# Cross attention of a decoder layer: two heads in the two halves of the array, keys split after turning

### What is the reference?

```python
q = (lat @ Wq).reshape(b, n, HEADS, DHEAD).transpose(0, 2, 1, 3)
k, v = jnp.split(ctx @ Wkv, 2, axis=-1)
k = apply_rope(k.reshape(b, s, HEADS, DHEAD).transpose(0, 2, 1, 3), cos, sin)
attn = jnp.clip(jnp.einsum('bhnd,bhsd->bhns', q, k) * scale, -11.0, 11.0)
out = jnp.einsum('bhns,bhsd->bhnd', jax.nn.softmax(attn, axis=-1), v)
return out.transpose(0, 2, 1, 3).reshape(b, n, INNER) @ Wo + bo
```

### What was edited?

The sum of the rotated key now has two buffers and is turned as it is, two heads at a time: four transposes for a piece in place of eight. The split happens behind the turning: ScalarE casts the high part out of PSUM, VectorE subtracts it from PSUM for the low part, so that the rows of both tiles are 64 of one head and 64 of the other. Queries are split the same way, in one instruction for both heads, and the DMA copies are gone. Scores are three products for each head (high x high, low x high, high x low) on 64 rows, the two heads in turn, each head in a PSUM bank of its own. The loop goes by double units (one pair of heads, two tiles of context): the two ring buffers of a double unit hold one head each, GpSimd adds those of the first head and VectorE those of the second, and the product with ones takes both sums, so that the adding on VectorE is gone. The ring of probabilities grows from 6 to 8 buffers. The pieces stand at other steps of the plan.

```diff
-S_RING, PROBS = 3, 6
-ADDS = CT // 2 - 1
+JS = CT // 2
+ND = XP * JS
+HPAIRS = XP // 2
+S_RING, PROBS = 3, 8
+ADDS = JS - 1
...
-        for p in range(XP):
-
-            sp.wait_ge(q2lo_done, 2 * p + 2)
-            for a in range(2):
-                mine, other = slice(a * XD, (a + 1) * XD), slice((1 - a) * XD, (2 - a) * XD)
-                sp.dma_start(q2[other, p % 2, a].bitcast(F32), q2[mine, p % 2, a].bitcast(F32)).then_inc(q_dup[p % 2], 16)
...
-            pool.tensor_tensor(key[:], rot_a[:].rearrange("p h a d -> p h (a d)"),
+            if i >= 2:
+                pool.wait_ge(kt_mm, i - 1)
+            pool.tensor_tensor(key[:, i % 2], rot_a[:].rearrange("p h a d -> p h (a d)"),
                                rot_b[:].rearrange("p h a d -> p h (a d)"), ALU.add).then_inc(key_done, 1)
-            pool.wait_ge(key_done, i + 1)
-            pool.wait_ge(khi_done, i + 1)
-            pool.tensor_tensor(key_hl[:, i % 2, :, 1, :], key[:], key_hl[:, i % 2, :, 0, :], ALU.subtract).then_inc(klo_done, 1)
...
-            for c in range(4):
-                mm = pe.transpose(ps[:, turned_bank(i, g), c * P:(c + 1) * P], key_hl[:, i % 2, 4 * g + c].rearrange("p a d -> p (a d)"), ident[:])
+            pe.wait_ge(klo_done, i)
+            for c in range(HPAIRS):
+                mm = pe.transpose(ps[:, turned_bank(i), c * P:(c + 1) * P], key[:, i % 2, 2 * c:2 * c + 2].rearrange("p a d -> p (a d)"), ident[:])
             mm.then_inc(kt_mm, 1)
...
-            for a in range(2):
-                h = 2 * (p % (XP // 2)) + a
-                for part_q in range(2):
-                    mm = pe.matmul(ps[:, u % S_RING, a * NQ:(a + 1) * NQ], k_t[:, h, kt * P:(kt + 1) * P], q2[:, p % 2, a, part_q, :],
-                                   start=(part_q == 0), stop=(part_q == 1))
+            for kk in range(2):
+                keys_at = slice((2 * j + kk) * P, (2 * j + kk + 1) * P)
+                for n, (k_part, part_q) in enumerate(((k_hi, 0), (k_lo, 0), (k_hi, 1))):
+                    for a in range(2):
+                        mine = slice(a * XD, (a + 1) * XD)
+                        mm = pe.matmul(ps[:, (2 * d + a) % S_RING, kk * NQ:(kk + 1) * NQ], k_part[mine, pair, keys_at], q2[mine, p % 2, part_q, :],
+                                       start=(n == 0), stop=(n == 2))
             mm.then_inc(s2_mm, 1)
...
-            src = acc_s[:] if what is None else what
-            for a in range(2):
-                mm = pe.matmul(ps[a * XD:(a + 1) * XD, QD_BANK, NQ:2 * NQ], ones[:], src[:, a * NQ:(a + 1) * NQ], start=first, stop=last)
+            for kk in range(2):
+                for a in range(2):
+                    mm = pe.matmul(ps[a * XD:(a + 1) * XD, QD_BANK, NQ:2 * NQ], ones[:], sources[a][:, kk * NQ:(kk + 1) * NQ],
+                                   start=(first and kk == 0), stop=(last and kk == 1))
...
+        for d in range(ND + LAG):
+            p, j = divmod(d, JS)
+            if d < ND:
+                scores_cross(d)
+            if d >= LAG:
+                weigh(d - LAG)
+            pieces(UNITS.get(d, ()))
+            if j == 0 and p + 1 < XP:
+                queries(p + 1)
+            if j == 2 and 0 < p < XP:
+                pe.wait_ge(accp_done, p * ADDS)
+                pe.wait_ge(accd_done, p * ADDS)
+                sums(p - 1, (acc_p, acc_d))
...
-            act.copy(k_t[:, 4 * g:4 * g + 4, t * P:(t + 1) * P], ps[:, bank, :].rearrange("p (h k) -> p h k", k=P)).then_inc(kt_done, 1)
+            act.wait_ge(kt_mm, i + 1)
+            act.copy(k_hi[:, :, t * P:(t + 1) * P], ps[:, turned_bank(i), :].rearrange("p (h k) -> p h k", k=P)).then_inc(khi_done, 1)
...
-            for a in range(2):
-                mine = slice(a * XD, (a + 1) * XD)
-                act.copy(q2[mine, p % 2, a, 0, :], ps[mine, QD_BANK, 0:NQ]).then_inc(q2hi_done, 1)
+            act.copy(q2[:, p % 2, 0, :], ps[:, QD_BANK, 0:NQ]).then_inc(q2hi_done, 1)
...
-        def high_key(i):
-
-            dve.wait_ge(rot_done, i + 1)
-            if i >= 2:
-
-                dve.wait_ge(kt_mm, 2 * (i - 1))
-            dve.tensor_tensor(key_hl[:, i % 2, :, 0, :].bitcast(F32R), rot_a[:].rearrange("p h a d -> p h (a d)"),
-                              rot_b[:].rearrange("p h a d -> p h (a d)"), ALU.add).then_inc(khi_done, 1)
+        def low_key(i):
+
+            _, t, (k_hi, k_lo), _ = kv(i)
+            dve.wait_ge(khi_done, i + 1)
+            at = slice(t * P, (t + 1) * P)
+            dve.tensor_tensor(k_lo[:, :, at], ps[:, turned_bank(i), :].rearrange("p (h k) -> p h k", k=P), k_hi[:, :, at].bitcast(F32),
+                              ALU.subtract).then_inc(klo_done, 1)
...
         def low_queries(p):
-            dve.wait_ge(q2hi_done, 2 * p + 2)
-            for a in range(2):
-                mine = slice(a * XD, (a + 1) * XD)
-                dve.tensor_tensor(q2[mine, p % 2, a, 1, :], ps[mine, QD_BANK, 0:NQ], q2[mine, p % 2, a, 0, :].bitcast(F32),
-                                  ALU.subtract).then_inc(q2lo_done, 1)
-
-        def add_sums(p):
-            dve.wait_ge(accp_done, (p + 1) * ADDS)
-            dve.wait_ge(accd_done, (p + 1) * ADDS)
-            dve.wait_ge(den2_mm, p)
-            dve.tensor_tensor(acc_s[:], acc_p[:], acc_d[:], ALU.add).then_inc(accs_done, 1)
+            dve.wait_ge(q2hi_done, p + 1)
+            dve.tensor_tensor(q2[:, p % 2, 1, :], ps[:, QD_BANK, 0:NQ], q2[:, p % 2, 0, :].bitcast(F32), ALU.subtract).then_inc(q2lo_done, 1)
```

More of the change, by code:

```diff
@@ L197, in decoder_layer @@
     rot_a, rot_b = (m.sb(n, [P, HALF, 2, XD // 2]) for n in ("rot_a", "rot_b"))
-    key = m.sb("key", [P, HALF, XD])
-    key_hl = m.sb("key_hl", [P, 2, HALF, 2, XD])
+    key = m.sb("key", [P, 2, HALF, XD])
     places = m.shared(
@@ L301, in decoder_layer @@
     NO = None
-    STEPS = plan((1, NO, NO, NO, NO, NO, 0), (2, NO, NO, NO, NO, 1, 2), (3, 0, 1, 2, 3, 6, 7), (4, 4, 5, 6, 7, 12, 13),
-                 (5, 8, 9, 10, 11, 16, 17), (6, 12, 13, 14, 15, 22, 23),
-                 (7, 18, 19, 20, 21, 25, 26), (8, 25, 26, 28, 29, 33, 34), (9, 31, 32, 33, 34, 36))
+    STEPS = plan((1, NO, NO, NO, NO, 0), (2, NO, NO, NO, NO, 2), (3, 0, 1, 2, 3, 6), (4, 4, 5, 6, 7, 11),
+                 (5, 8, 9, 10, 11, 15), (6, 12, 13, 14, 15, 20),
+                 (7, 18, 19, 20, 21, 25), (8, 25, 26, 28, 29, 33), (9, 31, 32, 33, 34, 36))
     ASIDE = 12
@@ L357, in kv, with turned_bank, acc_count @@
         half, t = divmod(i, CT)
[L358 to L363, removed]
+        return half, t, ((k_h0, k_l0), (k_h1, k_l1))[half], (val_0, val_1)[half]
+    def turned_bank(i):
+        return V_BANK if i in LATE else KT_BANK
+    def acc_count(v):
+        p, j = divmod(v // 2, JS)
+        return p * ADDS + max(j, 1)
     def low_context(eng, i):
@@ L457, in _ @@
         sp.dma_start(w_q[:], io["xWq"].rearrange("(c p) n -> p c n", p=P)).then_inc(wq2_in, 16)
-        for p in range(XP):
-            sp.wait_ge(q2lo_done, 2 * p + 2)
-            for a in range(2):
-                mine, other = slice(a * XD, (a + 1) * XD), slice((1 - a) * XD, (2 - a) * XD)
-                sp.dma_start(q2[other, p % 2, a].bitcast(F32), q2[mine, p % 2, a].bitcast(F32)).then_inc(q_dup[p % 2], 16)
[L465 to L477, removed]
+        sp.wait_ge(kk_mm, PIECES)
+        sp.dma_start(xw_o[:], io["xWo"].rearrange("(c p) n -> p c n", p=P)).then_inc(wo2_in, 16)
+        sp.wait_ge(pv2_mm, ND // 2)
+        sp.dma_start(gate[:], io["gateT"].rearrange("(c p) e -> p c e", p=P)).then_inc(gate_in, 16)
+        sp.dma_start(e_bias[:], io["ebias"].rearrange("(a n) -> a n", a=1).broadcast_to([P, NE])).then_inc(gate_in, 16)
+        sp.dma_start(s_up[:], io["supT"].rearrange("(c p) n -> p c n", p=P)).then_inc(shared_in, 16)
+        hid0 = 0
+        for j, n in enumerate(HCH):
+            sp.dma_start(s_down[0:n, j, :], io["sdownT"][hid0:hid0 + n]).then_inc(shared_in, 16)
+            hid0 += n
         for t in range(QT):
@@ L569, in _ @@
             hid0 += n
[L570 to L576, removed]
-                else:
-                    pool.wait_ge(accp_done, p * ADDS + kt // 2 - 1)
-                    pool.tensor_tensor(acc_p[:], acc_p[:], probs_2[:, u % PROBS], ALU.add).then_inc(accp_done, 1)
-            for what, i in UNITS.get(u - 1, ()):
+        for d in range(ND):
+            p, j = divmod(d, JS)
+            b = 2 * d
+            if j and d < ND - 1:
+                pool.wait_ge(clip_done, b + 1)
+                if j == 1:
+                    pool.wait_ge(den2_mm, p)
+                    pool.tensor_tensor(acc_p[:], probs_2[:, (b - 2) % PROBS], probs_2[:, b % PROBS], ALU.add).then_inc(accp_done, 1)
+                else:
+                    pool.wait_ge(accp_done, p * ADDS + j - 1)
+                    pool.tensor_tensor(acc_p[:], acc_p[:], probs_2[:, b % PROBS], ALU.add).then_inc(accp_done, 1)
+            for what, i in UNITS.get(d - 1, ()):
                 if what == MADE_KEYS:
                     keys(i)
```

(198 more changed lines are left out.)

70 lines of the change are left out of this document (26 added, 44 removed).

### Where does the old version spend its time?

The page is one execution under the profiler, slowest core; times in us unless marked ns, Lnnn a source line. Parts: engine busy times, 40 slices in busy tenths (PEclk is TensorE's granted clock), DMA queues, the critical chain, the costliest instruction groups (busy, mean ns, idle before and its releaser), DMA issues.

```text
span 284.6 us, 5027 instructions; the slowest of 8 cores (272.6 to 284.6 us)
## 1 busy us (share of the span) xinstructions
PE 254.0 (89%) x1652; PEld 181.7 (64%) x1652; DVE 195.7 (69%) x410; ACT 141.2 (50%) x302; POOL 114.4 (40%) x112
## 2 busy tenths in 40 slices
PE   5919698989998999999999999999896999998981
PEld 5517586767876887877766656665554766675860
DVE  2264585868878785376897898989383376757555
ACT  1253458868797855345655344445151333213481
POOL 5413665334816042325952352737060232600360
PEclk9978799999999999999999999999796899999996
DMA  6989967589986703001011010174859130000001
GB/s 153 229 165 188 200 177 240 136 287 272 271 262 213 208 2 150 0 2 36 1 40 36 3 38 0 39 101 71 217 69 220 24 71 0 2 0 0 2 1 37
DMA packets 22328, 29.63 MB, mean 104 GB/s; under 512 B 4000, under 2 KB 16000, under 8 KB 22304
## 3 DMA queue, kind: packets, MB, share of 16 engines
q1 hardware_dynamic: 20688, 26.17, 34.4%
q0 software_dynamic: 1616, 3.15, 7.4%
HBM read 20.40 MB, written 8.13 MB: 100 GB/s over the span
## 4 chain that ended last, share of the span: by engine, by line
PE 54%; DMA 18%; DVE 12%; issue 5%; ACT 5%; POOL 3%; SPq 2%; DVEq 0%; ACTq 0%; POOLq 0%
PE ps L663 9%; PE ps L884 9%; PE ps L903 8%; DMA q<-q 5%; PE ps L701 4%; PE ps L739 4%; DMA scratch_r<-r_sb 3%; DMA ctx_in<-in_ctx 3%; DMA scratch_q<-q_hl 3%; PE ps L844 3%; DMA qst<-scratch_q 2%; PE ps L929 2%; PE ps L753 2%; PE ps L986 2%; DMA bias<-scratch_r 2%
## 5 line engine op out<-in xcount | busy, mean ns | idle before, releaser
L1221 ACT ACTIVATE probs<-ps 128x512 f32<-128x512 f32 x64 | 38.3, 598 | 61.3 <-PE ps L884 61.1
L884 PE MATMUL ps<-q,k_t 128*128 128x256 f32 x256 | 49.2, 316 | 4.0 <-DMA q<-q 4.0
L884 PEld LDWEIGHTS ps<-q,k_t 128*128 128x128 f32 x256 | 36.7, 195 | 22.1 <-issue 16.2
L523 POOL TENSOR_TENSOR key<-rot_a,rot_b 128x512 f32<-128x512 f32 x16 | 25.1, 1570 | 63.3 <-DVE rot_b L1337 63.3
L1490 DVE TENSOR_SCALAR probs<-probs 128x512 f32<-128x512 f32 x64 | 34.0, 535 | 23.3 <-ACT probs L1221 22.9
L903 PE MATMUL ps<-probs,val 128*64 128x256 f32 x256 | 43.0, 417 | 0.5 <-DVE probs L1490 0.4
L663 PE MATMUL ps<-w_hi,c_hi 128*128 128x512 f32 x64 | 28.6, 446 | 0.5 <-DVE c_lo L368 0.5
L579 POOL TENSOR_TENSOR acc_p<-acc_p,probs 128x512 f32<-128x512 f32 x16 | 20.5, 1282 | 20.3 <-DVE probs L1490 20.3
L1368 DVE CUSTOM_DVE_ANT_0 sc<-ps,bias 128x512 f32<-128x512 f32 x32 | 21.7, 681 | 6.9 <-PE ps L727 4.1
L663 PE MATMUL ps<-w_lo,c_hi 128*128 128x512 f32 x64 | 25.7, 401 | 0.0
L663 PE MATMUL ps<-w_hi,c_lo 128*128 128x512 f32 x64 | 25.6, 401 | 0.0
(11 more groups left out here) (177 smaller groups left out, 466.3 us busy)
## 6 DMA issues: line engine op xcount, KB each, us to landing
scratch_r<-r_sb SPq DMA_DIRECT2D x8, 512.0 KB, 5.2
scratch_r<-r_sb SPq DMA_DIRECT2D x8, 384.0 KB, 3.5
bias<-scratch_r SPq DMA_DIRECT2D x8, 384.0 KB, 4.0
stage<-in_xWkv SPq DMA_DIRECT2D x4, 512.0 KB, 8.3
bias<-scratch_r SPq DMA_DIRECT2D x8, 256.0 KB, 5.4
q<-q SPq DMA_DIRECT2D x16, 128.0 KB, 2.3
kst<-k_hl SPq DMA_DIRECT2D x12, 128.0 KB, 5.9
moe_up<-in_upT POOLq DMA_DIRECT2D x4, 352.0 KB, 6.8
```

Of the source, the lines that this page charges most:

```text
L523: pool.tensor_tensor(key[:], rot_a[:].rearrange("p h a d -> p h (a d)"), rot_b[:].rearrange("p h a d -> p h (a d)"), ALU.add).then_inc(key ...
L884: mm = pe.matmul(ps[:, u % S_RING, a * NQ:(a + 1) * NQ], k_t[:, h, kt * P:(kt + 1) * P], q2[:, p % 2, a, part_q, :], start=(part_q == 0), ...
L1221: act.activation(probs_2[:, u % PROBS], ps[:, u % S_RING, :], ACT.Exp, scale=XD ** -0.5).then_inc(exp2_done, 1)
```

### How long did it take before?

| | us |
|---|---|
| time, median of 3 | 284.22 (284.13 to 285.49) |
| span of the profiled execution, slowest core (core 1) | 284.6 |
| spans of the 8 cores | 272.6 to 284.6 |
| TensorE busy in that span | 254.0 (89%) |
| VectorE busy | 195.7 (69%) |
| ScalarE busy | 141.2 (50%) |
| GpSimd busy | 114.4 (40%) |
| share of the DMA copies of the queries in the chain that ended last | 5% |

### What happened to the run time?

Run time went up by 6.6%.

The changed kernel takes 303.51 us (median of 4, 300.9 to 306.94) against 284.37 us before: ratio 1.0657, 95% interval 1.0581 to 1.0734. It is slower by 19 us where 31 us less were forecast.

What follows compares the result with a forecast made beforehand. TensorE was taken to bound the cross attention, with VectorE close behind. Savings of 9 (scores, alternations) + 14 (query copies) + 6 (turning) + 2 (key chain) = 31 us gave 253 us, 8 times in 10 between 243 and 266.

Steps and rivals of the forecast that it cites:

- TensorE bounds the cross attention, with VectorE close behind: Cross attention: TensorE is the limit, 9.61 us busy of the 10 from 180, VectorE close behind.
- the next limit: Cross attention: VectorE soon becomes the limit, so 9 us are counted of the 14 from scores.
- Scores: Cross attention, a double unit: two heads overlap, six slots take 0.7 us against 1.14; 0.44 x 32, 14 us less.
- Fewer alternations between scores and weighing: TensorE, cross attention: half as many alternations between scores and weighing save perhaps 3 us.
- doubled sums: TensorE, cross attention: the doubled sums give back 3 us.
- The DMA copies of the queries: Cross attention: copies leave; with their casts, issue and the low clock behind them, 14 us less.
- Half the turning and one GpSimd step less: Transposes halve: 4 us in self attention, 2 in cross attention; one GpSimd subtraction off each key's chain, about 2 us.
- The rival to the slower side: Cross attention scores: no overlap, 195 ns weight load a product, twelve 2.3 us against 1.14; 299 us; slower 0.03.

Runs made afterwards that it cites:

- both edits: Changed kernel with two buffers for each running sum and the reciprocals at the third double unit: 274.82 us median of five, ratio 0.9637 to the kernel before.

### Why was the prediction wrong?

The main cause of the slower kernel is a loop of waits between TensorE and VectorE that the change closed. It cost TensorE 20.3 us of idle time in five turns, and most of these turns a stretch at the lower clock besides. The change makes the product with ones read the running sums themselves, in place of a third buffer in which VectorE had added them; so the first add of a pair must wait for the product with ones of the pair before. It also puts both reciprocals into the last double unit of a pair (before, they stood in its fifth and seventh unit of eight), and the next queries, which go to the same PSUM bank that the reciprocals read, wait for them. Between the sums on TensorE and the queries on TensorE then lay 7.9 to 8.3 us of VectorE's work, and TensorE had 3.8 us of its own to fill them (4.7 in one turn). Before the change TensorE had not waited there at all. With two buffers for each sum and the reciprocals one double unit earlier, and not one instruction of work less, this wait was 0.6 us and the kernel took 274.82 us in place of 303.51 (medians; the spans of the profiled executions are 267.9 and 298.8 us). The two buffers alone left 7.7 us of the wait, the earlier reciprocals alone 3.0 us.

The loss is idle time and a slower clock together. In the changed kernel TensorE is idle for 27.8 of the 132 us from 130 us on; in the one with both edits for 7.7 of 100. That is 20 of the 30.9 us between the two spans. The rest goes with the clock: behind four of the five idle times the granted clock was at 0.50 for some us, where the twelve score products of a double unit took up to 1.58 us in place of 0.91; in the kernel with both edits the granted clock is 1.00 from 150 to 240 us.

Point by point:

- That TensorE bounds the cross attention, with VectorE close behind, held of the kernel before. The step that failed is the one from there to a sum: the prediction took durations off two engines and compared their totals, and put the waits of the new order at nothing without following them. They were 20.3 us of idle time and the low clock behind it. VectorE was named as the next limit by its work; it held TensorE up by its place in a loop, while it was busy for only 64% of the span.
- Scores were forecast at 0.70 us for a double unit against 1.14, for 14 us in all. They took 0.91: 0.23 x 32 = 7 us. The direction was right, the size half of the forecast. A product on 64 rows has a pace of 0.076 us (0.91 for twelve), below the 0.12 of a full-height one (0.47 for four), whether the two heads alternate or three products of one come in a row. The Trainium skill, "TensorEngine Tiling (Array Packing)", section "Theoretical Speedup", gives up to 2x for a contraction of 64 rows or less. An estimate by its full 2x, six slots of the best pace before (0.1175 us), is 0.71 us; the measured 0.91 us is 1.55x (12 x 0.1175 against 0.91), within the "up to".
- Fewer alternations between scores and weighing, 3 us: eight weighing products take 1.01 us where two units took 2 x 0.58, which is 4.8 us over 32 double units. With the 7 us of the scores, less the 3 us of doubled sums, TensorE saves 9 us. That this is the 9 us that the prediction had entered is luck: it had got there by another way, 14 us less what VectorE takes as the next limit.
- The DMA copies of the queries were priced at 14 us from their place on the chain of waits. The kernel before with most of these copies left out was only 3.2 us faster (interval 0.2 to 6.3). Two of them had 6.22 and 6.84 us on the chain. The chain followed one path back; beside it TensorE had other work for nearly all of that time, and its own idle time before those products was 4.0 us. This term was mis-sized by about 11 us.
- Half the turning and one GpSimd step less: forecast 4 + 2 us up to the start of the cross attention. It starts 3.2 us earlier (132.9 against 136.1), half of that. In the cross attention itself TensorE was busy with turning for 3.1 us in the kernel with both edits, against 5.2 before, the 2 us that were forecast.
- The rival to the slower side, that the row tiles don't overlap and each product is paced by a weight load of 195 ns (2.3 us for twelve), is ruled out by the 0.91 us. The kernel became slower by another way.

Contention between VectorE and GpSimd made the loop longer, and is the second part of the cause. The first adds of a pair on both engines are released by the same event in the changed kernel (they begin at 175.67 and 175.71 us), and the later ones overlap too: VectorE's adds into the running sum took 1307 ns on average against 756 before, its clips 628 against 535. With GpSimd's adds cut to 2 columns, a turn of the loop took 5.5 us in place of 7.9, the wait before the queries fell from 20.3 to 7.1 us, and the one execution with every core at the higher clock took 277.99 us, as much of the loss given back as by either edit to the order alone. The Trainium skill, "SBUF — State Buffer", section "SBUF: two separate sides", says that a VectorE instruction with two SBUF inputs and a GpSimd one that reads SBUF share a port pair as an exclusive lock, so that the later one blocks for the whole of the other. The trace agrees in most places: VectorE's adds took 691 ns undisturbed; one that began 0.29 us behind an add of GpSimd of 1.40 us took 1.66 us, and GpSimd's first adds, 0.04 to 0.05 us behind VectorE's, took 1.78 us where its last ones took 1.26. Two adds of VectorE took 1.95 and 1.98 us though they began 0.10 and 0.14 us ahead of GpSimd's, which this order does not explain. Contention without the order doesn't make the wait: with the reciprocals moved alone, VectorE's clips and adds took 62.8 us against 63.3, nearly as slowed as before, and the wait went to 3.0 us.

Of the 31 us that were forecast, the kernel with the loop cut gives about 10 by the ratio of the times (0.9637), which rests on several executions, and 16.7 by the spans of one profiled execution each (284.6 and 267.9 us). By the spans 12.9 us lie in the cross attention (101.5 us from the first score to the last projection, against 114.4), where 25 had been forecast, and about 11 of the missing 12 are the mis-sized copies; 3.8 us lie ahead of it, where 6 had been forecast.

What stays open: a stall of 3.8 us at the start of the cross attention, where turning one key waits for the low part of the key before to be taken out of the single bank, is seen in the trace, and its removal wasn't tried. Nor were one head's products run alone, which would show whether the two halves of the array overlap. The change also put the key and value pieces at other steps and made the ring of probabilities longer; neither was measured by itself.

### What carries over to other kernels?

When a change merges buffers or regroups a loop, draw for one turn of the new loop who waits for whom across the engines, and compare the latency around each cycle with the work that the limiting engine has in the meantime: 7.9 us against 3.8 to 4.7 here made a kernel with less work 6.6% slower. A running sum that the next stage reads directly wants two buffers, and whatever frees a shared PSUM bank wants to be first in its engine's queue, not behind the clips. Price a wait by the idle time of the engine that is the limit, not by its length on the chain of waits (4.0 us of idle time against 13 us on the chain; 3.2 us, 0.2 to 6.3, were its worth).

### What did the runs show of the hardware?

The clock turned waits of TensorE into more than their length: behind four of five idle times of the changed kernel, 4.11 to 4.45 us long, the granted clock was 0.50 for some us, and twelve score products took up to 1.58 us in place of 0.91. The length of the idle time alone doesn't tell whether the clock falls: behind one of 3.22 us in the changed kernel it stayed at 1.00, while in the kernel before it was 0.50 from 202 to 204 and from 216 to 222 us, behind idle times of 1.71 and 2.32 us. A mean over 10 us hides this, since the low time lies behind the idle time: the stretch from 190 to 200 us, with 4.45 us of idle time, has 0.94, and the low time falls to the next one, which has 0.88. Products of fp32r on 64 rows have the same pace, 0.91 us for twelve, whether two heads on different rows alternate or come three at a time. In the kernel before, the four products on 128 rows took 0.47 us behind other products of full height and 0.67 us behind the weighing in tiles of 64 columns.
